# Identity transposes in TensorE's waits: six layer norms and a time mix

## The diff under test

In every norm but the first, TensorE's program begins with a hardware loop that transposes the 128x128 identity into bank 3 of the norm's four, 32 times, or 104 times in the double norm. In the time mix it begins with a loop of 40 such transposes into bank 7 of eight. The norm's own transposes and the time mix's projections write these banks later, in program order. `time_mix` gets `ident` as an argument for that.

```diff
 def layernorm(nc, sems, name, X, ident, outs, affine=None, s_affine=None, twice=False, loads=None, x_load=None):
...
             @block.tensor
             def _(pe):
+                if x_load is None:
+                    with pe.Fori(0, 104 if twice else 32):
+                        pe.transpose(psT[3][:, 0:P], ident[:, :], ident[:, :])
                 for g in range(4):
                     c, half = g % 2, g // 2
                     for j in range(4):
...
-def time_mix(nc, sems, X, xT, w, cols, s_w):
+def time_mix(nc, sems, X, xT, ident, w, cols, s_w):
...
             @block.tensor
             def _(pe):
+                with pe.Fori(0, 40):
+                    pe.transpose(bank[7][:, 0:P], ident[:, :], ident[:, :])
                 for g in range(12):
                     m, oc, blk = g // 4, g // 2 % 2, g % 2
                     if g % 4 == 0:
...
-            time_mix(nc, sems, X, xT, w, col, s_w)
+            time_mix(nc, sems, X, xT, ident, w, col, s_w)
```

## The computation

```python
x = x + L0_xattn(layernorm(x), ctx)        # 16 heads, 1601 keys of 64 features
x = x + L0_attn(layernorm(x))              # 16 heads, causal
x = x + L0_ffn(layernorm(x))               # 16 experts, 4 chosen, and a shared one
x = x + L1_xattn(layernorm(x), ctx[:, :64])
x = x + layernorm(x)                       # the norm before the time mix is applied twice:
x = x + time_mix(layernorm(x) * ln_w + ln_b)   # k, v, r projections, a scan over time, out projection
x = x + L1_ffn(layernorm(x))               # 64 experts, 8 chosen, and a shared one
```

## Baseline

| what | before |
|---|---|
| median of three runs | 1582.81 us |
| profiled execution, its own time | 1585.09 us |
| its span | 1583.0 us |
| TensorE matmuls busy | 1370.4 us, 87% of the span |
| VectorE busy | 927.8 us, 59% |
| ScalarE busy | 685.6 us, 43% |
| GpSimd busy | 898.0 us, 57% |
| mean granted TensorE clock | 0.932 of full speed |

### One profiled run, no edit

One profiled execution on the slowest core, in us unless ns is written; L12 is line 12 of the kernel. 1 busy time (PEld: TensorE's weight loads), 2 busy tenths in 40 slices (PEclk: granted clock), 3 DMA queues, 4 the chain that ended last, 5 costly groups with the idle time before them and its releaser, 6 DMA issues. The chain is left out here.

```text
span 1583.0 us, 21313 instructions
## 1 busy us (share of the span) xinstructions
PE 1370.4 (87%) x7256; PEld 986.1 (62%) x7256; DVE 927.8 (59%) x1684; ACT 685.6 (43%) x1308; POOL 898.0 (57%) x622
## 2 busy tenths in 40 slices
PE   6699999998999999987658999976735369999998
PEld 6466666666666666663336888852422248888886
DVE  4767677775777777416974333346779953333333
ACT  0466666665666666502214333323414033333332
POOL 2198888887888887725313555526304115555553
PEclk9699999999999999998879999988977569999999
DMA  8000000000000000000003334310000024334432
GB/s 255 11 11 11 11 11 12 12 11 13 12 12 11 11 12 1 1 1 27 0 17 89 114 116 116 106 37 0 1 27 0 1 62 116 106 104 116 116 108 62
DMA packets 48990, 73.67 MB, mean 47 GB/s; under 512 B 29628, under 2 KB 31932, under 8 KB 48480
## 3 DMA queue, kind: packets, MB, share of 16 engines
q1 hardware_dynamic: 48896, 72.47, 16.3%
HBM read 71.07 MB, written 1.38 MB: 46 GB/s over the span
## 5 line engine op out<-in xcount | busy, mean ns | idle before, releaser
L706 DVE TENSOR_REDUCE la_nm<-la_psS 128x1 f32<-128x400 f32 (+1 forms) x512 | 281.8, 572 | 78.8 <-PE la_psS L465 55.8
L644 ACT ACTIVATE la_PT<-la_psE 128x512 f32<-128x512 f32 x384 | 228.7, 600 | 203.9 <-PE la_psE L489 185.7
L1247 POOL TENSOR_TENSOR f_hlo<-f_h,f_hhi 128x512 fp32r<-128x512 f32 x116 | 149.9, 1292 | 249.8 <-ACT f_hhi L1395 249.8
L1451 DVE TENSOR_TENSOR f_t<-f_psU,f_cw 128x512 f32<-128x512 f32 x116 | 80.2, 691 | 300.3 <-PE f_psU L1279 300.2
L537 POOL TENSOR_TENSOR la_PS<-la_PS,la_PT 128x1536 f32<-128x1536 f32 x64 | 221.3, 3458 | 7.1
L465 PE MATMUL la_psS<-la_KThi,la_Q 128*128 128x400 f32 (+1 forms) x512 | 190.2, 385 | 9.9 <-DVE la_Q L698 5.8
L1395 ACT ACTIVATE f_hhi<-f_h 128x512 fp32r<-128x512 f32 x116 | 73.3, 632 | 272.6 <-DVE f_h L1456 272.6
L488 PE MATMUL la_psE<-la_Q,la_KThi 128*128 128x512 f32 (+1 forms) x416 | 169.2, 407 | 5.0 <-issue 4.3
L501 PE MATMUL la_psV<-la_PT,KV 128*64 128x256 f32 x1536 | 171.2, 379 | 0.0
L533 POOL TENSOR_TENSOR la_PS<-la_PT 128x1536 f32<-128x1536 f32 x32 | 111.9, 3498 | 104.2 <-ACT la_PT L644 87.8
L489 PE MATMUL la_psE<-la_Qm,la_KTlo 128*128 128x512 f32 (+1 forms) x416 | 165.7, 398 | 0.0
(11 more groups left out here) (307 smaller groups left out, 2608.2 us busy)
## 6 DMA issues: line engine op xcount, KB each, us to landing
f_cw<-f_combine SPq DMA_DIRECT2D x88, 256.0 KB, 3.9
f_Wraw<-in_f_stream SPq DMA_DIRECT2D x58, 384.0 KB, 4.5
raw<-in_ctx SPq DMA_DIRECT2D x16, 384.0 KB
lw_wq<-in_wq SPq DMA_DIRECT2D x1, 2048.0 KB, 17.0
lw_wo<-in_woT SPq DMA_DIRECT2D x1, 2048.0 KB, 22.1
f_cw<-f_combine SPq DMA_DIRECT2D x4, 448.0 KB, 3.8
lw_wkcq<-in_wkcqT SPq DMA_DIRECT2D x1, 1536.0 KB, 13.1
f_cw<-f_combine SPq DMA_DIRECT2D x4, 384.0 KB, 4.0
```

The costliest lines, as they stand in the source:

```text
L644: act.activation(weights_of(qt, kt), psE[kt % 3][0:rows(kt), :], ACT.Exp).then_inc(s_ex, 1)
L706: dve.tensor_reduce(nm[:, k, c:c + 1], psS[c % 2][:, 0:min(b, KEYS) - a], AX.X, ALU.max).then_inc(s_mx, 1)
L1247: pool.tensor_tensor(hlo[blk][:, :], h[blk][:, :], hhi[blk][:, :].bitcast(F32), ALU.subtract).then_inc(s_hlo, 1)
```

## Measured

The kernel now needs 3.7% more time.

| | before | after |
|---|---|---|
| median | 1582.84 us (1581.93 to 1586.56, 6 runs) | 1642.19 us (1640.07 to 1643.56, 6 runs) |
| span of the profiled execution | 1583.0 us | 1640.8 us |
| TensorE matmuls busy | 1370.4 us | 1466.5 us |
| VectorE busy | 927.8 us | 928.3 us |
| mean granted TensorE clock | 0.932 | 0.921 |

The kernel became slower: ratio 1.0369, 95% interval 1.0356 to 1.0383. VectorE and ScalarE do the same work in the same busy time (ScalarE 685.6 us in both); only TensorE's grew, and its clock did not rise.

A forecast was written before the change was run, and what follows sets the result against it. VectorE was taken to set the end where the change acts, with TensorE losing its clock while waiting. Gains of 8.0, 3.2, 1.0 and 0.5 made 12.7 us; less 2 for overruns, 1582.8 - 10.7 = 1572 us, 1565 to 1584 in 8 of 10 cases.

The forecast's parts named there:

- At 0.136 us each 32 fillers last 4.4 us and 104 last 14.2 us, within their waits: Filler ahead of the norms: fits waits of 6.87 and 16.11 us, less block entry; 8.0 and 26 us at slow clock.
- The way to the other side: Filler loops: branch paid every turn, 0.3 us; overruns 15 and four times 2.7 us, ending at 1596; slower by over 0.2%: 0.20.
- the gain of 12.7 us: Whole kernel: norms 8.0, head attentions 3.2, routers 1.0 and time mix about 0.5 us, before 2 us off for overruns.
- if it holds the fast clock: Norms' waits: condition that filler keeps TensorE's fast clock, so 16 transposes need about 2.2 us, 1.8 less.
- The mechanism of the gain: TensorE's idle waits in norms: clock drops to 0.50 there; filler work keeps it fast, speeding transposes and matmuls behind.
- A norm's 16 transposes: Five norms: from 4.01 to about 2.2 us on the fast clock; counted as 1.6 us gained each, 8.0 in all.
- The routers: Router matmuls after another 3.95 us of idle time, where the clock may fall again: 0.5 us each, 1.0 gained.
- In the time mix: Projections there: VectorE is busy 9.03 of 10 us, so faster matmuls give only about 0.5 us.
- The first projections of the two head attentions: Behind the norms: first 16 recorded matmuls took 8.62 us, second 16 7.03; 1.6 us back in each attention, 3.2 together.

## Looking back

### Why the prediction was wrong

I forecast 1572 us from 1582.8; the kernel took 1642.2 us. What failed is the step that priced a turn of the loop like a transpose among many.

- **"At 0.136 us each 32 fillers last 4.4 us and 104 last 14.2 us, within their waits": the failed step, and the main cause of the outcome.** A turn with one transpose took 0.385 us, at either clock, so 104 turns took 40.48 us and 32 took 12.56, in waits that leave about 15 and 5.3 us. The norm's transposes started 25.1 us late in the double norm and 7.1 us late in each of four others, and the projections another 9.3 us late in the time mix: 62.8 us, against a span that grew by 57.8. The same transposes took 11.54 us for 104 both written out without a loop (the kernel took 1579.5 us) and with eight in a turn (1578.6 us), and a loop with one transpose in 14 turns in a norm, 38 in the double norm and 14 in the time mix, which ends with the wait, took 1582.5 us. So it is the turn of a loop with too little work in it, and neither the transpose nor a price of entering a loop. Which part of the turn takes the time is not shown; the trace has no wait there. The rows of before could not give that price: they show a transpose among many, and TensorE's loops in the kernel before have long bodies.
- **The way to the other side was named, with too small a price.** The prediction saw that a loop of one transpose pays at every turn, put an estimated 0.3 us on a turn, which no row of before shows, and came to 1596 us. With 0.385 us a turn the same sum has overruns of 40.0 - 16.1 = 23.9 us in the double norm and 4 x (12.3 - 6.9) = 21.6 us in four others, and ends near 1616. The rest is the entry into each block, which shortens the waits, the time mix, which that sum left out and which lost 9.3 us, and the gain of 12.7 us, which it still credited in full and of which some 5 us came.
- **The condition "if it holds the fast clock": with one transpose a turn it did not.** The granted clock was 0.51 during the 40.5 us of the double norm's filler. Where the same transposes followed one another at 0.111 us it was 1.00 for 11.6 us. The prediction's sum took filler that lies in the wait for filler that holds the clock; the two come apart once the transposes are spread out.
- **The mechanism of the gain was right for filler that is dense and lasts until the wait ends.** With 46 transposes in a norm, 136 in the double norm and 54 in the time mix, written out, the kernel took 1573.7 us, 0.9938 of before, and the transposes of all five norms were fast. With 32, 104 and 40 written out it took 1579.5 us. There most fillers ended 1.7 to 3.8 us before the wait did; the norm's transposes were slow behind three of them (clock 0.64 in the second norm and 0.57 in the double) and fast behind one.
- **The sizes of the terms, by that best kernel, were off in both directions, so that its 1573.7 us lies near the forecast of 1572 is in part luck.** A norm's 16 transposes went from about 4.0 to 3.03 us, in the double norm from 3.69 to 3.02, and the matmuls behind the five norms started 4.2 us sooner in all, where 8.0 were forecast. VectorE sets that floor: it needs 2.67 us for a norm's eight tiles, and 16 transposes whose tiles lay ready took 1.91 us at a clock of 1.00. The routers gave nothing: 4.16 us of idle time lie ahead of them and they start slow again. In the time mix about 0.9 us came, for 0.5. The first projections of the two head attentions went from 8.62 and 9.35 to 7.11 us, 3.75 in all against 3.2 forecast; but they took 7.11 us as well with the sparse loop that fits, whose kernel was no faster than before, so this is not shown to come from the filler. About 3 us of that trace's gain lie in no term: 1.6 in the time mix's output projection and 1.3 in the last stage.

The Trainium skill, page Advanced Engine Details and Errata, section Control Flow Timing, gives about 51 ns for an unconditional branch and 108 ns for a compare-and-branch. An estimate from one of each would be 0.16 us a turn. The trace's turn of 0.385 us is longer, also less the 0.111 us of a dense transpose, and the measurement decides.

Plain float32 matmuls of the identity, in the place of 32, 104 and 40 transposes written out, ended at 1580.9 us with the clock at 1.00 in the double norm's filler and 0.57 behind it, the same as transposes. The Trainium skill, page TensorE: Matmul & The Clock Gate, Part 4, says that transpose mode does not count as activity in the same way. This case's trace does not agree for float32 transposes of 128x128: with 32, 104 and 40 of them written out they held a clock of 1.00 for 11.6 us in the double norm, and in the fourth norm it rose from 0.50 to 1.00 while they ran.

### What to carry to other kernels

A hardware loop is priced by its turn: put enough work into the body that the engine outlasts the turn, here eight transposes of 0.111 us against a turn of 0.385 us, or write the work out. Filler is only free while it ends before the wait does, and here it kept the clock reliably only where it was dense and ended within about 0.3 us of it; read both from the first row behind the filler, which should still wait a little for its producer. A high busy share in the trace is no proof of a busy array, here 40.36 of 40.50 us at a clock of 0.51: look at the granted clock of the same stretch. And ask of a term that came true whether it also came true in a kernel that gained nothing.

### What the runs showed of the hardware

- A loop turn on TensorE with one 128x128 float32 transpose took about 0.385 us at either clock, and with eight in the body the loop cost nothing that the trace shows (11.54 us for 104, as without a loop).
- With one transpose every 0.385 us the granted clock was 0.51 over 40.5 us; with one every 0.111 us it was 1.00 over 11.6 us.
- After 3.7 us of dense transposes and a pause of 1.7 us, the next 16 transposes took 3.91 us in one norm, at a mean granted clock of 0.64, and 3.03 us in the next norm of the same trace. With pauses of 0.17 to 0.31 us they took 3.02 to 3.03 us in five norms of five.
